# Edges of a graph layer ranked two node tiles a pass with offsets added by products, and own rows weighed tile by tile during the placement

## The diff under test

- Two tiles are ranked in one pass: ScalarE's mask is 1 at an edge of the even tile and 1024 at one of the odd tile, so that one scan counts both and its last column holds both totals. The pass that counted edges is dropped.
- The first slot of each tile is no longer the start of its scan. It is split in two limbs, GpSimd spreads each over a diagonal, and TensorE multiplies diagonals and masks (8 products of 418 or 417 columns a pair of tiles) and sums them in PSUM; VectorE adds the sums at the end. Totals are taken in five groups of five passes.
- The turns of the nodes and the key maxima run beside the ranking. The second pass of the context moves into the degree stage: its projections and sums stand ahead of each pair's degree products on TensorE, its exponents and copies ahead of each pair's loop one-hots on ScalarE.
- Own rows are weighed by one operation per tile behind the batches of one-hots in the second half of the placement's products, and no longer at the start of layer 0.

The diff is cut to its core; where changed definitions of buffers and tables are not spoken of, they are left out.

```diff
-        if q >= 2:
-            pe.wait_ge(self.s_reduced, q - 1)
+        if q >= 1:
+            pe.wait_ge(self.s_reduced, q)
         for c in range(KD):
-            mm = pe.matmul(self.k.bank[6 + q % 2][:, 0:len(tiles) * P].rearrange("p (t n) -> p t n", n=P),
+            mm = pe.matmul(self.k.bank[6][:, 0:len(tiles) * P].rearrange("p (t n) -> p t n", n=P),
...
     def project(self, pe, t):
-        if t == 0:
-            pe.wait_ge(self.s_negated, 1)
-            pe.wait_ge(self.s_preset, 5)
...
-    def second_pass(self, pe):
-        self.project(pe, 0)
-        for t in range(TILES):
-            if t < TILES - 1:
-                self.project(pe, t + 1)
-            self.sum(pe, t)
+    def pair(self, i):
+        return range(2 * i, min(2 * i + 2, TILES))
...
         def _(act):
             act.activation(placing.numbers, k.iota[:, :], ACT.Copy).then_inc(placing.s_deg, 1)
+            for i in range(PAIRS):
+                for t in k.context.pair(i):
+                    k.context.split(act, t)
+                placing.loops_by_scalar(act, i)
+            placing.root(act)
...
             act.activation(apply_w, k.bank[7][:, :], ACT.Copy).then_inc(s_kept, 1)
-            for i in range(PAIRS):
-                placing.loops_by_scalar(act, i)
-            placing.root(act)
             placing.high(act)
 
         @block.tensor
         def _(pe):
+            k.context.project(pe, 0)
+            for i in range(PAIRS):
+                for t in k.context.pair(i):
+                    if t < TILES - 1:
+                        k.context.project(pe, t + 1)
+                    k.context.sum(pe, t)
+                placing.degree_products(pe, i)
...
-            for i in range(PAIRS):
-                placing.degree_products(pe, i)
             placing.slot_products(pe)
...
-    mask = [k.edge[8].bitcast(U16)[:, i * EC:(i + 1) * EC] for i in range(2)]
-    zeros = k.edge[7].bitcast(U16)[:, 0:EC]
+    wide = (EC + 1) // 2
+    cut = wide
+    mask = [k.work[:, 2752 + i * wide:2752 + (i + 1) * wide].bitcast(F16)[:, 0:EC] for i in range(8)]
+    mask += [k.edge[8].bitcast(F16)[:, i * EC:(i + 1) * EC] for i in range(2)]
...
+            for q in range(PAIRS):
+                if q % GROUP == 0:
+                    pool.wait_ge(s_limb, q // GROUP + 1)
+                if q >= 2:
+                    pool.wait_ge(s_start, q - 1)
+                for i in range(4):
+                    ins = pool.tensor_scalar(diag[4 * (q % 2) + i], k.ident[:, :],
+                                             limbs[i % 2][:, 2 * q + i // 2:2 * q + i // 2 + 1], None, ALU.mult)
+                ins.then_inc(s_diag, 1)
...
+            def start_group(g):
+
+                t = tiles_of(g)
+                dve.wait_ge(s_tot, g + 1)
+                link(dve.tensor_scalar(needi[:, t], k.bank[7][:, 16:16 + 2 * GROUP], GRP * P - 1.0, None, ALU.add))
+                link(dve.tensor_scalar(needi[:, t], needi[:, t], SHIFT + GRP.bit_length() - 1, None, ALU.logical_shift_right))
...
+                link(dve.tensor_copy(limbs[0][:, t], needi[:, t]))
+                dve.tensor_scalar(limbs[1][:, t], starti[:, t], -float(BIAS), float(LOW), ALU.add, ALU.mult
+                                  ).then_inc(s_limb, 1)
...
+            link(dve.tensor_scalar(tmp, tmp, 1, None, ALU.bitwise_and))
+            link(dve.tensor_copy(count[0], tmp))
+            link(dve.scalar_tensor_tensor(out=key, in0=hi, scalar=2.0, in1=count[0], op0=ALU.mult, op1=ALU.subtract))
+            dve.drain().then_inc(s_tab, 1)
...
-            link(dve.memset(zeros, 0))
+            dve.drain().then_inc(s_tab, 1)
-            junk = (tmp.bitcast(F32), count[1])
-
-            for b in range(TILES):
-                if b >= 2:
-                    dve.wait_ge(s_per, b - 1)
-                dve.tensor_scalar(junk[b % 2], hi, k.iota[0:EP, b:b + 1], None, ALU.is_equal, ALU.add,
-                                  accum_out=per[:, b:b + 1]).then_inc(s_per, 1)
-                if b >= 10 and (b - 10) % 3 == 0 and (b - 10) // 3 < context.BLOCKS:
-                    context.reduce(dve, (b - 10) // 3)
+            link(dve.memset(packs, 0.0))
+            link(dve.tensor_tensor(k.rb[:, :], k.rb[:, :], k.bfc[:, :], ALU.add))
+
+            for q in range(PAIRS):
+                s = q % 2
+                dve.wait_ge(s_mask, q + 1)
+                if q >= 2:
+                    dve.wait_ge(s_pos, 2 * (q - 1))
+                dve.tensor_tensor_scan(count[s], mask[q % 10], zeros, 0.0, ALU.add, ALU.add).then_inc(s_count, 1)
+                dve.wait_ge(s_count, q + 1)
+                if q >= 1:
+                    dve.wait_ge(s_pos, 2 * q)
+                dve.copy_predicated(packs, mask[q % 10].bitcast(U16), count[s]).then_inc(s_pos, 1)
+                dve.tensor_copy(fin[:, q:q + 1], count[s][:, EC - 1:EC]).then_inc(s_pos, 1)
+                if q % 2 == 0 and q >= 4:
+                    context.reduce(dve, (q - 4) // 2)
+                if q % GROUP == 0 and q > 0:
+                    start_group(q // GROUP - 1)
+                if q % GROUP == GROUP - 1:
+                    dve.wait_ge(s_pos, 2 * (q + 1))
+                    count_group(q // GROUP)
+            for q in range(11, context.BLOCKS):
+                context.reduce(dve, q)
             context.maximum(dve)
-            dve.wait_ge(s_tot, 1)
-
-            link(dve.tensor_scalar(needi, k.bank[0][:, 64:64 + TILES], GRP * P - 1.0, None, ALU.add))
...
+            start_group(PAIRS // GROUP - 1)
+
+            link(dve.tensor_copy(tmp, key))
+            link(dve.tensor_scalar(tmp, tmp, 1, None, ALU.bitwise_and))
+            link(dve.tensor_copy(odd, tmp))
+            link(dve.scalar_tensor_tensor(out=first, in0=key, scalar=2.0 * TILES, in1=odd, op0=ALU.is_lt, op1=ALU.is_gt))
+            link(dve.scalar_tensor_tensor(out=second, in0=key, scalar=2.0 * TILES, in1=odd, op0=ALU.is_lt, op1=ALU.mult))
...
+            dve.wait_ge(s_start, PAIRS)
+            for i, (at, end) in enumerate(((0, cut), (cut, EC))):
+                link(dve.tensor_tensor(count[0][:, at:end], k.bank[i][:, 0:end - at], away[0][:, at:end], ALU.add))
+                link(dve.scalar_tensor_tensor(out=count[1][:, at:end], in0=k.bank[2 + i][:, 0:end - at], scalar=1.0 / RADIX,
+                                              in1=away[1][:, at:end], op0=ALU.mult, op1=ALU.add))
             dve.wait_ge(context.s_preset, 1)
-            for b in range(TILES):
-                s = b % 2
-                dve.wait_ge(s_mask, b + 1)
-                if b >= 2:
-                    dve.wait_ge(s_pos, b - 1)
-                dve.tensor_tensor_scan(count[s], mask[s], zeros, start[0:EP, b:b + 1], ALU.add, ALU.add).then_inc(s_count, 1)
-                dve.wait_ge(s_count, b + 1)
-                if b >= 1:
-                    dve.wait_ge(s_pos, b)
-                dve.copy_predicated(pos, mask[s], count[s]).then_inc(s_pos, 1)
-            dve.wait_ge(s_pos, TILES)
+            link(dve.copy_predicated(pos, first, count[0]))
+            link(dve.copy_predicated(pos, second, count[1]))
...
+            link(dve.tensor_scalar(evenf[:, 0:TILES], k.iota[0:1, 0:TILES], float(UNROLL), float(UNROLL * LAG),
...
         def _(act):
-            def distance(b):
-                s = b % 2
-                if b >= 2:
-                    act.wait_ge(s_mask, b - 1)
...
+            def distance(q):
+                s = q % 2
+                if q >= 2:
+                    act.wait_ge(s_mask, q - 1)
+                act.activation(away[s], key, ACT.Abs, scale=-1.0, bias=k.iota[0:EP, 4 * q + 1:4 * q + 2]).then_inc(s_away, 1)
+
+            def find(q):
+                if q >= 10:
+                    act.wait_ge(s_pos, 2 * (q - 9))
+                    act.wait_ge(s_start, q - 9)
+                act.wait_ge(s_away, q + 1)
+                act.activation(mask[q % 10], away[q % 2], ACT.Relu, scale=1.0 - RADIX, bias=context.radix).then_inc(s_mask, 1)
+            act.wait_ge(s_tab, 1)
+            act.wait_ge(context.s_preset, 6)
+            distance(0)
+            for q in range(PAIRS):
+                if q < PAIRS - 1:
+                    distance(q + 1)
+                if q == 8:
+                    act.wait_ge(s_tab, 2)
+                find(q)
+                for t in range(2 * q, min(2 * q + 2, TILES)):
+                    context.keep(act, t)
             context.negate(act)
-            act.wait_ge(s_tab, 3)
-            distance(0)
-            for b in range(TILES):
-                if b < TILES - 1:
-                    distance(b + 1)
-                find(b)
-                context.split(act, b)
...
         def _(pe):
-            context.first_turns(pe)
...
+            def starts(q):
+
+                pe.wait_ge(s_diag, q + 1)
+                for i in range(4):
+                    for h, (at, end) in enumerate(((0, cut), (cut, EC))):
```

(229 more changed lines are left out.)

## The program it belongs to

```python
# 6250 nodes of 256 features; 106250 edges (src, dst), with one self-loop per node
def _gcn_conv(x, W, b, row, col, norm, n_nodes):      # norm = dinv[row] * dinv[col]
    h = x @ W
    msg = h[col] * norm[:, None]
    out = jax.ops.segment_sum(msg, row, num_segments=n_nodes)
    return out + b
# three such layers on layernorm(x), and on the same layernorm(x):
k = jax.nn.softmax(k, axis=2)                          # over the nodes
context = jnp.einsum('bhld,bhle->bhde', k, v)
out = jnp.einsum('bhde,bhld->bhle', context, q)
# their sum is added to x; then layernorm, top-2 of 8 experts, and their sum is added
```

## Baseline

| what | us |
|---|---|
| median of 3 runs (lowest, highest) | 4583.87 (4580.03, 4586.6) |
| the profiled execution: its own time, its span | 4580.1, 4578.3 |
| busy in the span: TensorE, VectorE, ScalarE, GpSimd | 3746.7, 2813.1, 2185.2, 2947.0 |
| ranking on VectorE: first and last instruction | 67.75 to 304.59 |
| degree stage: first one-hots, then the degrees read | 305.43, 492.12 |
| one-hot products: first VectorE operation, sums read | 508.49, 856.97 |
| first gather of layer 0 | 863.93 |
| granted TensorE clock in 150-200, 350-400, 600-650 us | 0.67, 0.57, 1.00 |

### Profiler output for the unedited kernel

How to read it: one execution, slowest core, us unless ns; L and a number is a source line. 1 busy time by engine, 2 the same in 40 slices (tenths; PEclk the granted TensorE clock), 3 DMA queues, 4 the chain that set the end, 5 groups by cost and what they waited for, 6 DMA issues and landing times. The chain is left out here.

```text
span 4578.3 us, 75140 instructions
## 1 busy us (share of the span) xinstructions
PE 3746.7 (82%) x12439; PEld 1908.8 (42%) x12440; DVE 2813.1 (61%) x5255; ACT 2185.2 (48%) x5907; POOL 2947.0 (64%) x3081
## 2 busy tenths in 40 slices
PE   2653699787877788799999999889999999779993
PEld 1433344344444444333333333334434444346662
DVE  6999888644444444456666666566666666554444
ACT  1566799645444454344444444344554454323331
POOL 0027777677777777577777777677777777544441
PEclk9655799789999999999999999999999999879997
DMA  2000100244444444477777777677777787621115
GB/s 81 1 1 1 57 0 0 69 123 132 129 131 132 129 131 133 123 217 223 221 220 221 222 220 223 180 215 222 222 223 221 222 259 221 185 76 61 61 60 188
DMA packets 274191, 658.92 MB, mean 144 GB/s; under 512 B 62107, under 2 KB 116314, under 8 KB 274108
## 3 DMA queue, kind: packets, MB, share of 16 engines
q0 software_dynamic: 191264, 556.55, 41.3%
q1 hardware_dynamic: 72048, 90.33, 5.8%
q10 hardware_dynamic: 10796, 11.14, 0.7%
HBM read 592.93 MB, written 65.78 MB: 144 GB/s over the span
## 5 line engine op out<-in xcount | busy, mean ns | idle before, releaser
L1222 POOL DMA_INDIRECT sb_work<-feats,sb_index x2424 | 2315.3, 955 | 818.8 <-issue 664.8
L1312 PE MATMUL bank<-sb_work 128*128 128x512 f32 (+1 forms) x4848 | 2095.0, 553 | 277.3 <-DMA sb_work<-feats,sb_index 228.6
L1247 DVE TENSOR_TENSOR sb_acc<-sb_acc,bank 128x512 f32 (+1 forms) x2424 | 1446.2, 597 | 1081.4 <-PE bank L1312 722.1
L1312 PEld LDWEIGHTS bank<-sb_work 128*128 128x128 f32 x4848 | 846.3, 195 | 1333.7 <-DVE sb_acc L1247 640.1
L1359 ACT ACTIVATE sb_work<-sb_iota,sb_slot_row 128x128 f32<-128x128 f32 x2424 | 770.0, 388 | 276.8 <-PE bank L1312 268.3
L1343 ACT ACTIVATE sb_index<-sb_slot_dst 128x8 int32 (+1 forms) x306 | 61.1, 202 | 1058.4 <-PE bank L1312 1048.4
L769 POOL DMA_INDIRECT slots<-sb_work x410 | 398.3, 971 | 130.0 <-issue 121.9
L1042 PE MATMUL bank<-sb_wts,sb_stage 128*128 128x512 f32 (+1 forms) x1176 | 450.7, 527 | 2.2 <-ACT sb_stage L1011 2.2
L1362 ACT ACTIVATE sb_work<-sb_work,sb_ones 128x512 f32<-128x512 f32 x606 | 437.4, 722 | 19.7
L738 PE MATMUL bank<-sb_work 128*128 128x440 f16 x1700 | 330.8, 351 | 33.9 <-DVE sb_work L725 20.0
L1042 PEld LDWEIGHTS bank<-sb_wts,sb_stage 128*128 128x128 f32 x1176 | 226.4, 193 | 202.0 <-issue 187.9
(11 more groups left out here) (267 smaller groups left out, 3208.9 us busy)
## 6 DMA issues: line engine op xcount, KB each, us to landing
sb_work<-feats,sb_index POOLq DMA_INDIRECT x2424, 3.6
feats<-sb_acc SPq DMA_DIRECT2D x98, 256.0 KB, 3.6
sb_work<-results SPq DMA_DIRECT2D x6, 1792.0 KB, 16.8
slots<-sb_work POOLq DMA_INDIRECT x410
feats<-sb_acc SPq DMA_DIRECT2D x1, 6272.0 KB
resid<-sb_mixing SPq DMA_DIRECT2D x49, 128.0 KB, 2.0
sb_stage<-resid SPq DMA_DIRECT2D x49, 128.0 KB
y_rows<-sb_wts SPq DMA_DIRECT2D x49, 128.0 KB
```

Source lines behind the costliest of these rows:

```text
L1222: pool.indirect_dma_start(out=self.ring[:, s, 0:self.width], out_offset=None, in_=k.feats[self.layer][:, :], in_offset=bass.IndirectOffset ...
L1247: dve.tensor_tensor(k.acc[:, bass.ds(t, 1), 0:self.width], k.acc[:, bass.ds(t, 1), 0:self.width], k.bank[j % self.BANKS][:, 0:self.width]. ...
L1312: pe.matmul(k.bank[j % self.BANKS][:, 0:self.width], self.hot[:, j, :], self.ring[:, j, 0:self.width], start=True, stop=True).then_inc(sel ...
```

## Forecast, written ahead of the run

VectorE was taken to set the pace before the products, and a chain through ScalarE and TensorE the degree stage. Ranking -86, degree stage +68 and own rows -12 us summed to -30 us: 4552 us, range 4518 to 4578.

## Measured

About level: a run takes 0.14% more time than it did.

| | before | after |
|---|---|---|
| median of 20 runs, us (lowest, highest) | 4584.25 (4577.34, 4586.62) | 4590.15 (4585.58, 4594.27) |
| the profiled execution: its own time, its span | 4580.1, 4578.3 | 4588.37, 4586.6 |
| ranking on VectorE, first to last instruction | 67.75 to 304.59 | 67.67 to 256.30 |
| degree stage: first one-hots, then the degrees read | 305.43, 492.12 | 257.13, 507.69 |
| one-hot products: first VectorE operation, sums read | 508.49, 856.97 | 524.23, 871.25 |

The kernel became slower by 0.14%: the ratio is 1.0014, with a 95% interval of 1.0008 to 1.0021. The ranking gained 48.2 us (236.8 to 188.6), the degree stage gave back 63.9 us (186.7 to 250.6), the scaling of the features between that stage and the products changed by +0.2 us and the products by -1.5 us.

What follows compares the result with a forecast made beforehand.

Steps and rivals of the forecast that it cites:

- -86 us for the ranking: Ranking on VectorE: count dropped and two tiles ranked a pass, so it falls from 237 us to about 150.
- +68 us for the degree stage: Degree stage with the context's second pass: 24 times about 2.8 us more, at rounds of 10.1 us.
- -12 us for the own rows: Layer 0: without the 13.28 us weighing on VectorE, which held a gather for 12.82 us, about 12 us come back.
- the ranking's terms as listed: Ranking: 50 and 146 us replaced by 78, plus 15 group operations, 8 key maxima, 7 parity and unpacking, 10 waiting.
- the 8 us of key maxima: Ranking: 8 us added back for key maxima, among the costs set against the dropped count and the halved passes.
- this chain: Degree round: one-hots 5.08 us, degree products 2.94, projections and bias 1.9, split and handovers 0.5; 10.4 us, taken as 10.1.
- The term of 10 us: Ranking: 10 us added back for waiting for the last offset products and final sums.
- The prediction's own rows: Profile rows cited for layer 0: a 13.28 us VectorE weighing held up a gather for 12.82 us.
- The way to a slower kernel: Degree rounds of 11.3 us at low clock and a ranking slowed 20 us: about 4600 us; chance of slower 0.09.

## Afterwards

### Why the prediction was wrong

The forecast was 4552 us, faster by about 30 us; measured were 4590.15 us, slower by 5.9 us. Its sum was -86 us for the ranking, +68 us for the degree stage and -12 us for the own rows. Measured in the traces: -48.2, +63.9 and -11.9 us. Two slips in the sum are small beside that: 30 us below its 4583.87 us is 4554 us, and the ranking's terms as listed give -78 us. They give -86 us only without the 8 us of key maxima, which already stood in the 237 us of the ranking before.

**The main cause of the outcome** is that the degree stage, which took in the context's second pass, grew by 63.9 us (186.7 to 250.6 us) and so gave back all that the other two parts gained. No engine was full: in 251 us GpSimd was busy for 189.9, VectorE for 178.6, TensorE for 161.8 and ScalarE for 144.5 us. Each round went in turn through ScalarE's one-hots, TensorE's degree products, the projection of the second context tile and its split. With both tiles of the next pair projected ahead of a pair's degree products, into two more banks, the stage took 183.8 us and the kernel 4521.26 us. The prediction had this chain right, and its size too: 10.1 us a round were forecast, and 10.1 us are the mean of the first 23 rounds; only the step to the last pair, which has a single tile, is shorter (5.3 us).

**The step that failed** is the ranking's: the sum granted "10 us in which the last offset products and final sums are waited for" and no time at all to GpSimd. VectorE waited 46.8 us in the ranking after its start: 28.4 us for masks, 11.3 us for the last offset products, 4.8 us for keys and 2.3 us for totals. The term of 10 us was about right for the last products; the waits for masks were put at nothing. In all that is 37 us more than granted, and the ranking fell to 188.6 us and not to about 150. VectorE's own work was sized well: the ranking without these waits is 141.8 us, and the sum left 140 us for it. The waits begin at GpSimd, which the change gives the spreading of the offsets over diagonals. These diagonals, four to a pass, take 0.60 us each alone, but 1.2 us when they start beside a masked copy and 1.9 to 2.2 us when beside a scan: 97 us for 100 of them. TensorE waits for them in order (36.4 us), its turns of the next node tiles stand behind that, and ScalarE, which copies those turns out of PSUM between two masks and waits 68.9 us for them, makes the masks late. With the diagonals made by ScalarE in place of GpSimd the ranking took 158.8 us and the kernel 4558.72 us: 29.8 of the 38 us by which the ranking was missed. That run takes away the diagonals' own time and their holding by VectorE together, so how much each cost is open. The other 8 us are of the size of the waits that stayed in it: 18.8 us (9.3 for masks, 4.6 for the last products, 2.6 for totals and 2.3 for keys), where the sum granted 10. What keeps these waits was not tried.

The prediction's own rows had told of it: a VectorE operation of 13.28 us held a gather of GpSimd for 12.82 us. It was read as the price of that one operation, and not as a sign for GpSimd's new work beside VectorE. The Trainium skill states a rule for such cases on the page "SBUF — State Buffer", section "Who interferes with whom": a VectorE instruction with two inputs in SBUF contends with a GpSimd instruction that reads SBUF. By that rule scan and masked copy, which both read two inputs there, hold the diagonals, and a maximum over PSUM does not; the trace agrees, with 1.93 us for a diagonal begun beside the scan and 0.60 us for one alone or beside a reduction. Scan and masked copy are not the only operations that hold a diagonal: two diagonals begun beside operations of 128x835 with one input, at the ranking's end, took 1.32 and 1.33 us.

**Own rows:** right. With the one operation back at the start of layer 0 a gather took 12.83 us again, the kernel took 4597.65 us, and the one-hot products kept their 347 us, so the spread operations did fit into idle time there.

**The way to a slower kernel** that the prediction named had two halves: degree rounds of 11.3 us, and a ranking slowed by 20 us by TensorE's offset products. The first did not come, with 10.1 us. The ranking was slower than forecast, by 38 us, but most of it came through GpSimd's diagonals, which the prediction did not name.

**Not settled:** the parts add to +2.4 us at the start of layer 0, and the medians differ by 5.9 us. In the two profiled executions the last gather of layer 2 stands 7.2 us later (3976.76 against 3969.57 us); most of this grows within layers 1 and 2, whose code is unchanged, and no run was made on it. Nor does any run have both the diagonals on ScalarE and the tiles projected ahead, so whether the two gains add up is not shown.

### What to carry to other kernels

Price an engine that a change gives its first real work, and price it beside what runs next to it, not alone. Where work is moved into a stage with idle engines, write down one round as a chain of handovers before adding busy times: here every engine had room, and the order alone cost the 64 us, which two spare banks and an earlier projection took back. An operation that stands in program order between two others passes its own delay on to them, as ScalarE's copies of the turns did to the masks.

### What the runs showed of the hardware

- A GpSimd operation of 128x128 elements (f16 from f32) took 0.60 us alone, about 1.17 us when started beside a masked copy of 1.10 us, and 1.93 to 2.22 us when started beside a scan of 1.90 to 2.03 us. VectorE paid little for it: its scans took 1.93 us in the mean with the diagonals on GpSimd, and 1.90 us with them on ScalarE.
- The same operation by ScalarE took 0.391 us in the mean (31.7 us busy for 100).
- The granted TensorE clock, 0.5 or 1 of full speed at a time, was 0.56 in the mean of the degree stage before (TensorE busy for 75.8 of 187 us), 0.74 after, with the context's products added (161.8 of 251 us), and 0.90 with both tiles projected ahead (130.9 of 184 us).
